# Window mask of the second query half: from products on TensorE to an addition inside VectorE's maximum instructions

## What was changed

For `k > 0` the mask product is dropped and the score product alone writes the bank. VectorE's one reduction over both heads becomes two `tensor_tensor_reduce`, one a head over 256 columns: each reads scores and mask, writes `-(score + mask)` back to the bank and gives the minimum of it, from 1e30 down, which is the negated maximum. A semaphore increment of VectorE's own (`settle`) is put ahead of each pair. The banks of `k = 0` stay as they were.

```diff
-                if k == 0:
-                    o = neg_max[:, 0, HG * g:HG * g + HG]
-                    i = ps_a[u % 2][:].rearrange("p (h k) -> p h k", h=HG)
-                else:
-                    o = neg_max[:, 1, HG * g + 2 * (k - 1):HG * g + 2 * k]
-                    i = ps_a[u % 2][:].rearrange("p (h k) -> p h k", h=2)
-                v.tensor_reduce(o, i, AX.X, ALU.max, negate=True).then_inc(max_done, 1)
+                if k == 0:
+                    v.tensor_reduce(neg_max[:, 0, HG * g:HG * g + HG],
+                                    ps_a[u % 2][:].rearrange("p (h k) -> p h k", h=HG),
+                                    AX.X, ALU.max, negate=True).then_inc(max_done, 1)
+                    return
+                settle(dve, dve_passed)
+                for c in range(2):
+                    i = ps_a[u % 2][:, c * T:(c + 1) * T]
+                    h = HG * g + 2 * (k - 1) + c
+                    last = v.tensor_tensor_reduce(i, i, mask_sb[:, 1, 0:T], -1.0, -NEG, ALU.add, ALU.min,
+                                                  neg_max[:, 1, h:h + 1])
+                last.then_inc(max_done, 1)
...
-                mm(bank, eye_b[:], mask_sb[:, min(k, 1), :], start=True, stop=False)
-                mm(bank, q, keys, start=False, stop=True).then_inc(sa_done, 1)
+                if k == 0:
+                    mm(bank, eye_b[:], mask_sb[:, 0, :], start=True, stop=False)
+                mm(bank, q, keys, start=k > 0, stop=True).then_inc(sa_done, 1)
```

## The computation

```python
q, k, v = (rot(query @ Wq.T), rot(query @ Wk.T), query @ Wv.T)
scores = jnp.einsum('bhqd,bhkd->bhqk', q, k) * sm_scale
mask = (j > i) | (j < i - (WINDOW - 1))
scores = jnp.where(mask[None, None], -jnp.inf, scores)
attn = jax.nn.softmax(scores, axis=-1)
out = jnp.einsum('bhqk,bhkd->bhqd', attn, v)
x = x + layernorm(out @ Wo.T + bo)
x = x + layernorm(moe(layernorm(x)))
```

## Where the time went without the edit

| | |
|---|---|
| median of 3 runs | 851.59 us |
| profiled execution, its own time | 848.64 us |
| its span | 846.9 us |
| TensorE matmul busy | 757.2 us (89%) |
| VectorE busy | 660.0 us (78%) |
| ScalarE busy | 551.0 us (65%) |
| granted TensorE clock, 50 to 650 us | 1.00 of full speed |
| chain of waits, by engine | TensorE 45%, VectorE 33%, issue 14%, ScalarE 4% |

### Profiler output for the unedited kernel

One profiled execution on the slowest core, in us unless ns is written; L12 is line 12 of the kernel. 1 busy time (PEld: TensorE's weight loads), 2 busy tenths in 40 slices (PEclk: granted clock), 3 DMA queues, 4 the chain that ended last, 5 costly groups with the idle time before them and its releaser, 6 DMA issues.

```text
span 846.9 us, 20715 instructions
## 1 busy us (share of the span) xinstructions
PE 757.2 (89%) x5572; PEld 497.2 (59%) x5652; DVE 660.0 (78%) x2059; ACT 551.0 (65%) x1214; POOL 482.6 (57%) x820
## 2 busy tenths in 40 slices
PE   1689999999999999999999999999997679999790
PEld 0356656666666666666665666666654367777690
DVE  8688788888888888888888888888997456755651
ACT  1367777777777777777777777777766314444661
POOL 6255665666565566556665555665655577764033
PEclk9999999999999999999999999999999879999996
DMA  8222222222222222222222222222221198122120
GB/s 238 64 65 65 60 52 61 54 52 53 59 56 56 59 53 50 54 57 50 50 56 56 59 54 58 53 52 60 54 51 27 26 150 228 47 50 62 31 77 17
DMA packets 68496, 54.47 MB, mean 64 GB/s; under 512 B 12576, under 2 KB 63520, under 8 KB 68448
## 3 DMA queue, kind: packets, MB, share of 16 engines
q1 hardware_dynamic: 63456, 48.75, 25.1%
q10 hardware_dynamic: 1872, 3.80, 1.6%
q0 software_dynamic: 3120, 1.35, 0.9%
HBM read 11.24 MB, written 9.08 MB: 24 GB/s over the span
## 4 chain that ended last, share of the span: by engine, by line
PE 45%; DVE 33%; issue 14%; ACT 4%; DVEq 1%; POOL 1%; ACTq 0%; DMA 0%; SPq 0%; POOLq 0%
DVE neg_max L466 8%; PE ps_w L1257 7%; PE ps_s L1407 6%; PE ps_a L1312 5%; PE ps_s L1326 4%; PE ps_a L1311 4%; DVE ln_h L87 3%; PE ps_w L1397 3%; DVE ln_t L100 3%; PE ps_a L1397 3%; DVE ln_t L97 3%; PE ps_o L1336 3%; DVE ln_y L103 2%; DVE rope_c L446 2%; DVE ln_mv L510 2%
## 5 line engine op out<-in xcount | busy, mean ns | idle before, releaser
L466 DVE TENSOR_REDUCE neg_max<-ps_a 128x2 f32<-128x512 f32 (+1 forms) x384 | 262.2, 684 | 66.1 <-PE ps_a L1312 65.9
L1077 ACT ACTIVATE probs<-ps_s 128x512 f32<-128x512 f32 x384 | 235.1, 613 | 50.5 <-PE ps_s L1326 47.7
L1312 PE MATMUL ps_a<-k_diag,qT_max 128*128 128x512 f32 x384 | 225.3, 587 | 5.0 <-DVE neg_max L466 5.0
L903 POOL TENSOR_SCALAR_AFFINE_SELECT probs<-probs 128x512 f32<-128x512 f32 x256 | 156.9, 637 | 75.9 <-ACT probs L1077 75.8
L1326 PE MATMUL ps_s<-q_diag,kT 128*128 128x512 f32 x384 | 186.7, 488 | 0.5 <-ACT probs L1077 0.5
L913 POOL TENSOR_SCALAR_AFFINE_SELECT probs<-probs 128x512 f32<-128x512 f32 x128 | 81.7, 639 | 96.3 <-ACT probs L1077 92.0
L1311 PE MATMUL ps_a<-mask_sb,eye_b 128*128 128x512 bf16 x304 | 119.3, 392 | 18.7 <-DVE neg_max L466 12.6
L1264 PEld LDWEIGHTS ps_w<-eye_r,aug 128*128 128x128 f32 x768 | 84.3, 141 | 26.4 <-issue 9.6
L1311 PEld LDWEIGHTS ps_a<-mask_sb,eye_b 128*128 128x128 bf16 x384 | 36.9, 96 | 104.2 <-DVE neg_max L466 54.5
L1264 PE MATMUL ps_w<-eye_r,aug 128*128 128x128 f32 x768 | 93.1, 245 | 3.6 <-ACT v_raw L1032 2.5
L1326 PEld LDWEIGHTS ps_s<-q_diag,kT 128*128 128x128 f32 x384 | 72.2, 188 | 20.3 <-issue 13.1
(11 more groups left out here) (138 smaller groups left out, 1329.1 us busy)
## 6 DMA issues: line engine op xcount, KB each, us to landing
k_diag<-kT SPq DMA_DIRECT2D x256, 64.0 KB, 2.0
q_diag<-qT SPq DMA_DIRECT2D x256, 64.0 KB, 2.0
x_dram<-x_sb SPq DMA_DIRECT2D x1, 4096.0 KB
out_x<-fin SPq DMA_DIRECT2D x16, 256.0 KB
w_sb<-in_w SPq DMA_DIRECT2D x8, 256.0 KB, 5.2
slot_tok<-tok_id,slot_i POOLq DMA_INDIRECT x64
probs<-in_masks SPq DMA_DIRECT2D x1, 512.0 KB, 3.9
ow_sb<-in_ow SPq DMA_DIRECT2D x2, 256.0 KB, 3.3
```

What stands on the lines that cost most here:

```text
L466: v.tensor_reduce(o, i, AX.X, ALU.max, negate=True).then_inc(max_done, 1)
L903: last = gp.affine_select(out=d, in_=d, compare_op=ALU.is_ge, fill=zero, base=1 - a, pattern=[[0, HG], [3 - 2 * a, P]], channel_multiplier ...
L1077: s.activation(o, i, ACT.Exp, scale=SM_SCALE).then_inc(exp_done, 1)
L1312: mm(bank, q, keys, start=False, stop=True).then_inc(sa_done, 1)
```

## Timing with the edit

Slower: a run takes 2.3% more time than it did.

The changed kernel takes 870.66 us (median of 4 runs, 870.09 to 871.16) against 851.24 us of the kernel before in the same comparison: ratio 1.0226, 95% interval 1.0208 to 1.0244. It is 19.4 us slower; the prediction had 839 us.

A forecast was written before the change was run, and what follows sets the result against it. VectorE was to set the pace almost everywhere: its floor of 17.3 us a sequence plus 1.6 us for pairs gives 18.9 us against 19.3 us. That gains 0.4 us times 32, 13 us: 839 us, range 818 to 885 us.

The forecast's parts named there:

- the side that was given 0.35: Whole kernel: the outcome slower by over 0.2%, chance 0.35, against 0.55 for faster and 0.10 for within 0.2%.
- VectorE's floor: Attention loop: VectorE's time a sequence without its waits for score products, 17.3 us, predicted to become 18.9 us.
- break-even: VectorE's pair of maxima: the extra cost at which the predicted gain vanishes, 0.25 us a pair, 0.42 us an instruction.
- the sum: VectorE's pair: 0.67 us for two instructions, 0.05 us increment, 0.04 us an instruction for handing out the value: 0.80 us.
- The way to the slower side: VectorE's maxima: reducing form with write back to PSUM slower than a plain instruction; at 0.50 us each, near 903 us.

## Review

### Why the prediction was wrong

The main cause of the 19.4 us is VectorE's time for the 256 banks. The masked maximum of two heads moves VectorE's next start by 0.73 us, the one reduction did by 0.60 us, and this 0.13 us reaches the end of the kernel almost in full: with the mask products kept and only the new maxima put in, the kernel took 881.8 us against 850.2 us, 31.6 us more. The other part of the change returned only 13.2 us: with the eight mask products a sequence left out and the old reduction kept it took 837.0 us. 31.6 - 13.2 is 18.4 us, against 19.4 us measured. The time lies inside the stated range of 818 to 885 us, on the side that was given 0.35.

- That each mask product costs TensorE about 0.22 us, 1.8 us a sequence: right as a size. With the masks left out a score product moves the next start by 0.24 us, where mask and score together took 0.45 us.
- **The step that failed:** "VectorE's floor, 19.3 - 2.0 = 17.3 us". The prediction took the 2.0 us a sequence in which VectorE waited for score products as slack that the missing masks would hand over, and charged VectorE's extra time against it. With the masks off and nothing else changed, a sequence went from 19.35 to 18.91 us: 0.44 us, not up to 1.8 us. Of the eight masks four lie in the 10.5 us of each sequence in which VectorE sets the pace, through its chain of small normalization steps, and return nothing. One more is followed by a bank that waits for its maximum anyway (1.10 us from bank to bank with and without the mask), and one lies beside a chain through ScalarE, 2.00 us from a score product to the projection with and without the mask. Only two return their 0.22 us. VectorE's two waits a sequence, 1.43 and 0.49 us, became 0.97 and 0.26 us, and did not go to nothing.
- That a pair would cost 0.20 us more than the reduction: too high, it was 0.13 us. Two instructions of 0.33 us and 0.04 us for handing out the value were right; the 0.05 us for the semaphore increment was not, since four times as many increments in the kernel before left it at 850.6 us. This error leaned the other way, so the forecast was wrong in spite of it.
- The break-even "0.25 us more a pair, 0.42 us an instruction" followed from the false slack (and its 0.42 us leaves out the 0.05 us for the increment that the sum has elsewhere). By the runs it is 0.44 / 8 = 0.055 us a pair: two plain reductions of one head each, at 0.66 us, already brought the kernel back to 851.9 us, even with no mask added anywhere.
- The way to the slower side was named in kind, VectorE's reducing form, but with a price (0.50 us an instruction, 903 us) that it does not have. The kernel became slower with the instruction at its ordinary cost.
- One effect was not foreseen. With more instructions in its loop VectorE seems to fetch code at the branch back (read from packets and waits; the trace does not name the fetch): 61 instruction packets in place of 27, and one sequence in three 20.5 us in place of 19.8 us. The same number of instructions, added as semaphore increments, cost nothing in the kernel before and about 2 us in the one without masks. So this is a small part of the loss: an estimate of 2 to 5 us, with seven times 0.7 us as the upper end. How much of it is the fetch in the changed kernel itself was not isolated.

VectorE's longer pairs reach the end even where TensorE sets the pace, because TensorE's next bank, and the rotary step, stand behind a pair. Three lines of the changed kernel:
```profile
383.22 0.51 PE L1319 MATMUL ps_a<-k_diag,qT_max 128*128 128x512 f32 x1
...
384.65 0.39 PE L1318 MATMUL ps_a<-mask_sb,eye_b 128*128 128x512 bf16 x1 [0.34 <-DVE neg_max L470]
...
391.47 0.40 PE L1319 MATMUL ps_a<-k_diag,qT_max 128*128 128x512 f32 x1
```
From the first bank to the second it is 1.43 us now, against 1.10 us in the kernel with the old reduction and the masks left out. From the last product ahead of the rotary step to that step (392.78 us) it is 1.31 us against 1.03 us. These two places hold 0.6 us of the 0.86 us that divide two ordinary sequences of these kernels (19.77 and 18.91 us); the rest is in VectorE's own stretch. The longer third sequence adds 0.22 us to the mean. With the masks kept, the pairs made an ordinary sequence 1.0 us longer (19.31 to 20.31 us) and a third sequence likewise (19.51 to 20.53 us). So without the masks 8 x 0.13 = 1.04 us comes out as the sum of two different things, and that it fits there to a few hundredths is chance. Why one sequence in three was 0.2 us longer in the kernel before too stays open.

The Trainium skill bears on this twice. The Trainium skill, "VectorE: DVE Perf Modes", in "Two Vector instructions with no wait between them", says that an operation which also writes out its accumulator is two instructions; the trace agrees, with 512 read-outs of 141 ns each. Read early, that doubles the number of instructions to be counted. The Trainium skill, "Runtime: NRT & Kernel Launch", in "Instruction fetch mechanics", says that a taken branch whose target has left the engine's window of code has to fetch it before execution goes on. The trace agrees in kind: with four semaphore increments more behind each of the 256 reductions there were 34 more instruction packets, and a wait of 2.50 us in place of 1.43 us at the branch.

### What to carry to other kernels

Where two engines take turns in setting the pace, the idle time of one is not slack of the loop: before work moves from the busier engine to the other, measure or estimate each direction by itself, what the loop gives back when the work is taken off and what it costs where it lands. Here the engine that was 89% busy returned 0.44 us for 1.8 us of work, and the one at 78% charged its full 1.05 us for the longer maxima. An instruction split in two costs on VectorE even when it reads no more data, here 0.06 us for 512 columns, and eight such splits a sequence cost about as much as leaving out eight products of 512 columns on TensorE gave back (the kernel with both took 851.9 us, the kernel before 850.2 us).

### What the runs showed of the hardware

- The masked maximum over 256 columns of PSUM runs as an operation and a read-out of 141 ns that overlaps the next one: it moves the next start by 0.35 us first and by 0.38 to 0.39 us as the second, against 0.33 or 0.34 us for a plain two-operand instruction of the same size.
- Semaphore increments on VectorE, four behind each of 256 reductions, did not change the time (850.55 against 850.17 us); in the kernel without masks they came with 2.2 us (839.17 against 837.0 us).
- A longer loop body on VectorE made its branch back wait about 1.1 us more and raised the instruction packets from 27 to 61. With 24 extra reductions and 24 increments in the body, 48 instructions more (the kernel with two plain reductions), it was 60 packets already; with 96 more it was 61.
